# A selective scan with channels on partitions, against 32 channels x 4 states on partitions

**Trace summary.** How to read it: one execution, slowest core, us unless ns; L and a number is a source line. 1 busy time by engine, 2 the same in 40 slices (tenths; PEclk the granted TensorE clock), 3 DMA queues, 4 the chain that set the end, 5 groups by cost and what they waited for, 6 DMA issues and landing times.

```text
span 31009.4 us, 294553 instructions
## 1 busy us (share of the span) xinstructions
PE 24057.2 (78%) x54108; PEld 9630.3 (31%) x54936; DVE 27305.2 (88%) x21600; ACT 17040.8 (55%) x28340; POOL 22017.7 (71%) x13612
## 2 busy tenths in 40 slices
PE   7777777777777777777777777777777777777777
PEld 3333333333333333333333333333333333333333
DVE  9888888888988888888898888888889888888888
ACT  5555555555555555555555555555555555555555
POOL 7767676766776767676677676767767767676766
PEclk8989898999898989888988998889998999888989
DMA  0000000000000000000000000000000000000000
GB/s 9 6 6 6 6 6 6 6 5 2 8 6 6 6 6 6 6 6 5 2 8 6 6 6 6 6 6 6 5 1 9 6 6 6 6 6 6 6 5 2
DMA packets 18536, 174.30 MB, mean 6 GB/s; under 512 B 1952, under 2 KB 2080, under 8 KB 7200
## 3 DMA queue, kind: packets, MB, share of 16 engines
q1 hardware_dynamic: 17312, 160.46, 1.5%
HBM read 157.31 MB, written 3.15 MB: 5 GB/s over the span
## 4 chain that ended last, share of the span: by engine, by line
issue 32%; DVE 25%; PE 20%; POOL 17%; ACT 4%; DVEq 1%; POOLq 1%; ACTq 0%
DVE hb L772 13%; PE ps L358 13%; DVE hb L759 12%; POOL hb L965 8%; PE ps L351 3%; POOL hb L932 2%; PE ps L296 2%; ACT ps L583 1%; POOL u_r L906 1%; POOL work L909 1%; POOL u_w L904 1%; PE ps L316 1%; PE ps L322 1%; POOL work L917 1%; ACT y L556 1%
## 5 line engine op out<-in xcount | busy, mean ns | idle before, releaser
L965 POOL TENSOR_TENSOR hb<-hb,crep 128x1536 f32<-128x1536 f32 x4608 | 15841.9, 3446 | 2052.2 <-DVE hb L772 1853.8
L358 PE MATMUL ps<-hb,cst 128*128 128x512 f32 x27648 | 14328.1, 659 | 721.7 <-POOL hb L965 630.1
L583 ACT ACTIVATE ps<-work,a_neg 128x512 f32<-128x512 f32 x13824 | 9491.0, 688 | 5344.7 <-DVE hb L772 5263.3
L772 DVE TENSOR_TENSOR_SCAN hb<-ps,carry,hb 128x512 f32<-128x512 f32 x6912 | 8370.2, 1268 | 84.5 <-DVE hb L759 16.4
L759 DVE TENSOR_TENSOR hb<-work,ps 128x1536 f32<-128x1536 f32 x4608 | 7987.1, 1733 | 247.3 <-POOL work L948 155.3
L772 DVE TENSOR_TENSOR_SCAN hb<-ps,hb 128x512 f32<-128x512 f32 x6912 | 7947.8, 1208 | 19.9
L358 PEld LDWEIGHTS ps<-hb,cst 128*128 128x128 f32 x27648 | 5541.9, 209 | 6765.0 <-issue 5269.2
L564 ACT ACTIVATE crep<-ps 128x512 f32<-128x512 f32 x4608 | 2718.2, 590 | 3410.1 <-PE ps L322 2768.2
L316 PE MATMUL ps<-parts,sel 128*128 128x512 bf16 x3816 | 1549.0, 406 | 3058.7 <-DVE hb L759 3042.9
L932 POOL TENSOR_TENSOR hb<-xvp,win 128x1024 f32<-128x1024 f32 x216 | 561.9, 2621 | 3946.4 <-ACT xvp L481 3946.4
L322 PE MATMUL ps<-parts,sel 128*128 128x512 bf16 x4572 | 1817.4, 398 | 1377.6 <-ACT u_r L529 554.3
(11 more groups left out here) (119 smaller groups left out, 17586.1 us busy)
## 6 DMA issues: line engine op xcount, KB each, us to landing
wout<-w_out SPq DMA_DIRECT2D x36, 1641.0 KB, 7.0
wscan<-w_scan SPq DMA_DIRECT2D x36, 1638.0 KB, 6.7
win<-w_in SPq DMA_DIRECT2D x36, 785.0 KB, 4.3
x<-x_in SPq DMA_DIRECT2D x4, 768.0 KB, 5.6
out<-x SPq DMA_DIRECT2D x4, 768.0 KB, 4.3
wscan<-w_tail SPq DMA_DIRECT2D x4, 756.5 KB, 4.1
sel<-c_bf SPq DMA_DIRECT2D x1, 1024.0 KB, 5.7
cst<-c_f SPq DMA_DIRECT2D x1, 192.5 KB, 2.7
```

Source lines behind the costliest of these rows:

```text
L358: mm = pe.matmul(ps[:, Y0 + d, :], ident, hb[:, m, d, :], start=False, stop=last and m == BODY - 1)
L583: nc.scalar.activation(ps[:, A0 + s % FREE_A, :], delta(kh)[:, s % DT, :], ACT.Exp, scale=a_neg[:, bass.ds(k * N * DT + i * STEPS + s, 1)] ...
L772: dve.tensor_tensor_scan(h, a, h, first, ALU.mult, ALU.add).then_inc(scan_done, 1)
L965: pool.tensor_tensor(hb[:, nn, :, :], hb[:, nn, :, :], spread_c(crep, nn), ALU.mult)\
```

**Timings so far.**

- median of 3 runs: 30991.2 us
- lowest, highest: 30990.35, 31019.83 us
- the profiled execution, its span: 31011.21 us, 31009.4 us
- VectorE busy: 27305.2 us (88%)
- TensorE busy: 24057.2 us (78%)
- GpSimd busy: 22017.7 us (71%)
- ScalarE busy: 17040.8 us (55%)
- DMA queue for data, share of 16 engines: 1.5%
- mean granted TensorE clock: 0.897 of full speed

**Computes.**

```python
x_dbl = einsum('bkdl,kcd->bkcl', xs, xproj_w)          # rows: 12 for delta, 16 of B, 16 of C
delta = softplus(einsum('bkrl,kdr->bkdl', dts, dt_w) + dt_b)
h = exp(d_t[..., None] * A) * h + (d_t * u_t)[..., None] * B_t[:, :, None, :]   # per step t
y_t = einsum('bkdn,bkn->bkd', h, C_t)                  # sum over the 16 states
```

**Modification.** The scan's unit becomes 32 channels x 4 states on the 128 partitions, over all 1024 steps: 192 units in a layer, in 48 groups of 4. Delta and delta·u of all directions are made first, in 12 slices of 128 x 1024, stored to DRAM, and read back four times over (32 channels, repeated for 4 states), one pair of loads per group; B and C rows are stored and read back with each row repeated on 32 partitions. ScalarE copies delta·u into PSUM for each group. Of the four products with B in a group VectorE makes three and GpSimd one. TensorE sums the 4 states of a unit with a 128 x 32 matrix, in four matmuls of 256 columns whose outputs lie on four sets of 32 partitions; the columns are read with a stride for the directions by columns. The result goes through DRAM once more to get channels back onto partitions, and the term with Ds is added then. The bf16 spreading of B and C, and the saved last step, are gone.

```diff
-DTS = 0
-KH = K * NH
-BODY = 4
-BODIES = N // BODY
-STEPS = BODY * DT
-UC = HALF // BODIES
-BODIES_L = KH * BODIES
-US = BODIES_L - BODIES
+ORDER = (0, 2, 1, 3)
+DG = DI // 32
+G = N // 4
+DGS = K * DG
+UNITS = DGS * G
+HBR = 6
+BCR = 6
+QL = L // 4
 RING = 4
...
-FREE_A, FREE_B, FREE_H, FREE_C = 3, 1, 4, 4
+FREE_A, FREE_Y = 2, 2
+M1V = G - 1
...
+                    def store_part(u):
+
+                        k, t = ORDER[u // DT], u % DT
+                        wait(delta_ready, it * (K * DT) + u + 1)
+                        sp.dma_start(dl_rows[k, t * 128:(t + 1) * 128, :], dl_stage[:, t, :]).then_inc(dl_stored[t], 16)
+                        wait(du_made, it * (K * DT) + u + 1)
+                        sp.dma_start(du_rows[k, t * 128:(t + 1) * 128, :], du_stage[:, t, :]).then_inc(du_stored[t], 16)
+
+                    def load_part(q):
+
+                        k, d = ORDER[q // DG], q % DG
+                        u = q // 4
+                        wait(dl_stored[u % DT], part_stored(u, it))
+                        if q >= 2:
+                            wait(exp_done, it * UNITS + G * (q - 1))
+                        sp.dma_start(dl_rep[:, q % 2, :],
+                                     dl_rows[k, d * 32:(d + 1) * 32, :].unsqueeze(0).to_broadcast([4, 32, L]))\
+                            .then_inc(dl_loaded[q % 2], 16)
+                        wait(du_stored[u % DT], part_stored(u, it))
+                        if q >= 2:
+                            wait(multp_done, it * DGS + q - 1)
+                            wait(du_ready, it * DGS + q - 1)
+                        sp.dma_start(du_rep[:, q % 2, :],
+                                     du_rows[k, d * 32:(d + 1) * 32, :].unsqueeze(0).to_broadcast([4, 32, L]))\
+                            .then_inc(du_loaded[q % 2], 16)
+
+                    for o in range(2):
+                        wait(xd_ready, it * (2 * NH) + NH * (o + 1))
+                        sp.dma_start(bc_rows[o], xd[64:128, o, :]).then_inc(bc_stored[o], 16)
+                    wait(bc_stored[0], it * 16 + 16)
+                    load_b(0)
+                    for t in range(1, BCR):
+                        load_b(t)
+                        load_c(t - 1)
+                    load_c(BCR - 1)
+                    for u in range(DT):
+                        store_part(u)
+                    load_part(0)
+                    load_part(1)
...
+                    for d in range(DG):
+                        wait(y_evac, FREE_Y + it * DGS + DGS - DG + d + 1)
+                        sp.dma_start(y_rows[d * 32:(d + 1) * 32, :].rearrange("d (q c) -> q d c", q=4), ysum[:, d, :])\
+                            .then_inc(y_stored[d // 4], 16)
+                    for t in range(DT):
+                        wait(y_stored[t], it * 64 + 64)
+                        sp.dma_start(y[:, t, :], y_rows[t * 128:(t + 1) * 128, :]).then_inc(y_loaded[t], 16)
...
+                    for u in range(K * DT):
+                        k, t = ORDER[u // DT], u % DT
+                        row = 32 * (k // 2)
+                        pe.wait_ge(xd_ready, it * (2 * NH) + NH * (k % 2 + 1))
+                        if u >= 2:
+                            pe.wait_ge(v_relu, it * (K * DT) + u - 1)
+                        for j in range(NH):
+                            mm = pe.matmul(dt_bank(u)[:, j * HALF:(j + 1) * HALF],
+                                           dtw[row:row + R, k % 2, t * 128:(t + 1) * 128],
+                                           xd[row:row + R, k % 2, j * HALF:(j + 1) * HALF], start=True, stop=True)
+                        mm.then_inc(dt_summed, 1)
+
+                    for s in range(UNITS):
+                        k, dg, d, g = unit(s)
+                        if g == 0:
+                            pe.wait_ge(y_evac, it * DGS + dg + 1)
+                            if dg >= DG:
+                                pe.matmul(ps[:, YB + dg % 2, 0:QL], ident, ysum[:, d, :], start=True, stop=False)
+                        pe.wait_ge(hc_done, it * UNITS + s + 1)
+                        for q in range(4):
+                            h = hb[:, s % HBR, q * QL:(q + 1) * QL]
+                            if k % 2:
+                                h = hb[:, s % HBR, :].rearrange("p (w h) -> p h w", h=H)[:, q * H // 4:(q + 1) * H // 4, :]
+                            mm = pe.matmul(ps[32 * q:32 * (q + 1), YB + dg % 2, 0:QL], sum4, h,
+                                           start=g == 0 and dg < DG, stop=g == G - 1)
+                        mm.then_inc(acc_done, 1)
+
+
...
+                    for u in range(K * DT):
+                        k, t = ORDER[u // DT], u % DT
+                        act.wait_ge(dt_summed, it * (K * DT) + u + 1)
+                        if u >= DT:
+                            act.wait_ge(dl_stored[t], part_stored(u - DT, it))
+                            act.wait_ge(du_made, it * (K * DT) + u - DT + 1)
+                        if u >= 2:
+                            act.wait_ge(v_step, it * (K * DT) + u - 1)
+                            act.wait_ge(delta_ready, it * (K * DT) + u - 1)
+                        bias = dtb[:, k * DT + t:k * DT + t + 1]
+                        ve, vw, vl = v_e[u % 2], v_w[u % 2], v_l[u % 2]
+                        nc.scalar.activation(ve, dt_bank(u), ACT.Abs, bias=bias).then_inc(v_abs, 1)
+                        nc.scalar.activation(dl_stage[:, t, :], dt_bank(u), ACT.Relu, bias=bias).then_inc(v_relu, 1)
+                        act.wait_ge(v_abs, it * (K * DT) + u + 1)
+                        nc.scalar.activation(ve, ve, ACT.Exp, scale=-1.0).then_inc(v_exp, 1)
+                        act.wait_ge(v_exp, it * (K * DT) + u + 1)
+                        nc.scalar.activation(vw, ve, ACT.Identity, bias=one_t[:, :]).then_inc(v_w1, 1)
+                        nc.scalar.activation(vl, ve, ACT.Ln, bias=one_t[:, :]).then_inc(v_ln, 1)
+
+                    def copy_du(q):
+
+                        act.wait_ge(du_loaded[q % 2], part_loaded(q, it))
+                        act.wait_ge(mult_done, ONE + it * (DGS * M1V) + q * M1V)
+                        nc.scalar.activation(du_bank, du_rep[:, q % 2, :], ACT.Copy).then_inc(du_ready, 1)
+
+                    def take_y(q):
+
+                        act.wait_ge(acc_done, HBR + it * UNITS + G * (q + 1))
+                        nc.scalar.activation(ysum[:, q % DG, :], ps[:, YB + q % 2, 0:QL], ACT.Copy).then_inc(y_evac, 1)
 
                     act.wait_ge(a_ready, it + 1)
-                    copy_c(it * BODIES_L * BODY, 0)
-                    copy_c(it * BODIES_L * BODY + 1, 1)
-                    for kh in range(KH):
-                        if kh == 0:
-                            act.wait_ge(v_delta, (it + 1) * DT)
-                        else:
-                            act.wait_ge(delta_ready, ONE + it * US + kh * BODIES)
-                        scan_body(kh, 0, True, False)
-
-                        with act.Fori(1, BODIES - (kh + 2 >= KH)) as i:
-                            scan_body(kh, i, False, False)
-                        if kh + 2 >= KH:
-                            scan_body(kh, BODIES - 1, False, True)
-                    store_y(KH - 1)
+                    copy_du(0)
+                    for s in range(UNITS):
+                        k, dg, d, g = unit(s)
+                        if g == 0:
+                            act.wait_ge(dl_loaded[dg % 2], part_loaded(dg, it))
+                        act.wait_ge(scan_done, it * UNITS + s + 1)
+                        col = (k * DG + d) * G + g
+                        nc.scalar.activation(a_bank(s), dl_rep[:, dg % 2, :], ACT.Exp,
+                                             scale=a_neg[:, col:col + 1]).then_inc(exp_done, 1)
+                        if g == 2 and dg + 1 < DGS:
+                            copy_du(dg + 1)
+                        if g == 3 and dg >= 1:
+                            if dg == 1:
+                                act.wait_ge(bc_stored[0], it * 16 + 16)
+                                act.wait_ge(bc_stored[1], it * 16 + 16)
+                            take_y(dg - 1)
+                    take_y(DGS - 1)
...
+                    def make_du(u):
+
+                        k, t = ORDER[u // DT], u % DT
+                        dve.wait_ge(delta_ready, it * (K * DT) + u + 1)
+                        if u >= DT:
+                            dve.wait_ge(du_stored[t], part_stored(u - DT, it))
+                        v = xc[:, t, :].rearrange("p (h w) -> p h w", h=H)
+                        if k % 2:
+                            v = v.rearrange("p h w -> p w h")
+                        dve.tensor_tensor(du_stage[:, t, :].rearrange("p (a c) -> p a c", a=H),
+                                          dl_stage[:, t, :].rearrange("p (a c) -> p a c", a=H), v, ALU.mult)\
+                            .then_inc(du_made, 1)
+
+                    for u in range(K * DT):
```

(196 more changed lines are left out.)

322 lines of the change are left out of this document (60 added, 262 removed).

**Outcome.** New time over old: 1.3519, so slower.

The kernel became much slower: 41922.2 us (median of 4 runs, 41868.57 to 41939.19) against 31002.68 us before, a ratio of 1.3519 with a 95% interval of 1.3495 to 1.3542. The profiled execution spans 41922.3 us.

A forecast was written before the change was run, and what follows sets the result against it. VectorE was taken to bound the scan, with GpSimd nearly binding. Per layer -70 + 75 + 8 = +13 us, with some 5 us for TensorE +18 us, times 36 about +650 us: 31,650 us, range 30,200 to 33,000 us.

The forecast's parts named there:

- the price of a group of the scan: Scan, group of four units: VectorE about 12.3 us, GpSimd 11.5 us, taken as 12.6 us with some mutual waiting.
- The instructions: Scan, VectorE per group: four scans at most twice 1208 ns each, three products two thirds of 1733 ns each.
- a saving of 70 us: Scan of each layer: 48 groups take 605 us, 70 us less than VectorE's 675 us before.
- The front: Ahead of the first scan: 12 delta slices and queued loads take about 95 us against 20 us, adding 75 us per layer.
- The way of the result y through DRAM: Behind the last unit of a layer: y's trip through DRAM adds about 8 us.
- The doubt about TensorE: Units by columns: four matmuls one after another would hold TensorE 3.6 us per unit, 14.3 us per group.
- The prediction's rival, near 32,900 us: Serial strided matmuls bind half the layer, adding about 40 us to it; no chance of its own given.
- 5 us for TensorE: Directions by columns: TensorE adds some 5 us per layer, raising +13 us to +18 us.
- The direction that came out, slower: Whole kernel: slower was given chance 0.60, faster 0.35, same 0.05.

**Why the prediction was wrong.**

**The main cause is the shape of the replicating loads.** With a leading dimension of 4 in their access pattern they had the share of four of the 16 DMA engines: 0.24 to 0.26, four or five packets under way at a time and 83 to 102 GB/s while only they ran, where stores of the same size had a share of 1.02, 15 to 19 packets and 416 GB/s. Loads of the same bytes with a leading dimension of 32 (the fast loads of what follows), with the lanes renumbered to fit and all else alike, took the kernel from 41922.2 us to 30702.81 us, which is 0.9902 of the kernel before (0.9886 to 0.9919). With the lanes kept, and only delta and delta·u loaded in four plain pieces of 32 rows, it took 33872.74 us, so most of the loss goes with these two loads. The Trainium skill states this in "DMA: Bandwidth & Descriptors", section "Rules for kernel authors": "an outermost dim of size c < 16 — e.g. a leading zero-stride broadcast of c copies — confines the whole DMA to at most c engines". The trace agrees: 0.26 of 16 engines is 4.2.

**The step that failed is the price of a group of the scan.** The prediction took 12.6 us, from what VectorE (12.3 us) and GpSimd (11.5 us) need, and gave the two loads of a group (delta and delta·u) no term at all. As made, a group took 16.5 us, or 17.4 us on average with the loads of B and C (835 us / 48). Of that, 13.4 us is the landing of delta·u behind delta. The loads were not hidden although each tile has two buffers: ScalarE copies the next group's delta·u into PSUM ahead of this group's last decay, and the next loads wait for that decay. Load, copy, decay and the next load thus form one chain. With the copy put behind the last decay and the loads left slow the kernel took 37636.65 us, so the order gives 4,286 us of the loss back; with fast loads the order costs nothing, as ScalarE's copy then waited 0.0 us for its load.

**The instructions were priced well.** Scans of 1024 took 2.28 us and VectorE's products 1.20 us, so four and three make 12.7 us, a little less as they overlap at the ends; with fast loads a group took 12.1 us, VectorE busy all of it, and the scan 580 us of a layer against 661 us before. The prediction had 605 us and a saving of 70 us; the saving is 81 us.

**The front was right in kind and short by the same cause.** The prediction put the 12 slices of delta ahead of the first scan, with a queue full of B and C loads, at 95 us against 20 us before, and added 75 us per layer. From ScalarE's first copy of projected rows to the first scan the front took 36 us before and 161 us after, 125 us more. Twelve loads of B and C held the queue 46 us ahead of the first store of delta, and ScalarE waited 49.7 us for that store and 15.9 us for a later one. With fast loads the front took 103 us, a growth of 67 us; GpSimd's two sums of a slice took 2.93 us and 3.26 us on average, where 3.2 us each was assumed. That 67 us lies so near to 75 us is in part luck. The 20 us for the kernel before ended at 1800.97 us, when VectorE still had a slice of delta to work on and the first scan was 13 us away:

```profile
1806.14 1.64 DVE L740 SCALAR_TENSOR_TENSOR hb<-hb 128x512 f32<-128x512 f32 x1
...
1813.88 2.34 DVE L772 TENSOR_TENSOR_SCAN hb<-ps,hb 128x512 f32<-128x512 f32 x2
```

The way of the result y through DRAM was put at 8 us; the rest of the layer grew by 5 us.

**The doubt about TensorE did not come true.** The prediction's rival, near 32,900 us, had the four matmuls of a unit run one after another, 3.6 us for strided columns. The records show all eight of a unit's (two for each matmul) in 1.08 us, at a granted clock of 0.50, that is 1.2 GHz, in the directions by rows and by columns alike, while one matmul over all 128 columns of weights took 1.22 us by itself: the four ran side by side. The stride did not count either. In the kernel before, one strided record of 512 columns followed another after 0.86 us (median) at both clock levels, and a contiguous one after 0.43 us at 2.4 GHz, but 0.85 us at 1.2 GHz. TensorE was busy 36% of the span, and with fast loads VectorE's scans and products never stood idle behind it. The mean granted clock fell from 0.897 before, when TensorE was busy 78% of the span, to 0.553. No cost of that shows in the scan: with fast loads it was 0.573, and the kernel was a little faster than before.

**The sum.** Forecast were +13 us per layer and 5 us for TensorE, some 650 us in all. With loads that use all engines it is -81 us for the scan, +67 us for the front and +5 us for the rest, -9 us, and 36 times that is -324 us; measured were about -303 us; 30702.81 us lies inside the forecast range of 30,200 to 33,000 us. The direction that came out, slower, was the forecast one by luck: the terms that the prediction did price, as measured with fast loads, add up to a slightly faster kernel. The 11,200 us on top come from the slow loads, some 255 us per layer in the scan, where they had no term, and 58 us in the front, where their term was too small.

**What to carry to other kernels.**

For a load that repeats rows, look at the order of its dimensions before its bytes: put the long dimension outermost, if need be by renumbering the lanes, and check the DMA share in a window in which only that load runs. When work moves onto loads, give every load of the inner loop a term: its landing time against the time from when its buffer is free to when its first reader comes. Count buffers by that chain of waits and not by their number, since a reader placed one step early can turn two buffers into one.

**What the runs showed that was not expected.**

- A load with the share of four engines holds back its issuer as well: loads of 512 KB held the queue 4.85 us each when several followed one another, against 0.6 us with a leading dimension of 32, and a store behind them waited although the stores, once they ran, had a share of 1.02.
- Four fp32 matmuls of 128 x 32 weights and 256 columns, with outputs on four sets of 32 partitions, took 1.08 us together at 1.2 GHz, strided or not, less than one matmul of 128 x 128 weights and 256 columns at the same clock (1.22 us). The Trainium skill, "TensorE: Matmul & The Clock Gate", section "Part 3: Packing small matmuls — row/col tiling", says that matmuls on different column tiles run concurrently in the array. The trace agrees: the first records of the four start within 0.02 us of one another.
- In these records strided columns cost TensorE time at the full clock only. In the kernel before, a 128 x 128 matmul of 512 columns went on to its next record after 0.86 us strided and 0.43 us contiguous at 2.4 GHz, and after 0.86 us and 0.85 us at 1.2 GHz (medians).
